# Output, feed-forward and middle-state loads placed further apart, and new delays in the clock that orders a two-layer attention kernel

### What is the reference?

```python
# x: 16 x 2048 x 1024, 16 heads of 64, 8 experts of rank 16, top 2
x = x + attn_a(layernorm(x))     # Wq, Wk, Wv, Wo with biases, head mask
x = x + ffn(layernorm(x))
x = x + attn_b(layernorm(x))     # W_query, W_key, W_val, W_out, no biases
x = x + ffn(layernorm(x))        # the same ffn weights

def attn(x):                     # per sequence and head
    a = softmax(q @ k.T / 8)     # 2048 x 2048
    return (a @ v) @ Wo.T

def ffn(x):
    logits = x @ router_w.T + router_b
    w = softmax(where(logits < second_largest, -1e9, logits))
    return x @ base_w.T + base_b + 2 * sum_e w[e] * (x @ lora_A[e]) @ lora_B[e]
```

### Which lines change?

Three loads are placed otherwise. The feed-forward weights come in eight pieces of half the size, one every four steps of the first pair of pass 1, where four pieces came in 16 steps; `ffn` waits for all eight. The output weights of layer b are placed one piece in four steps within the last pair of pass 2, as soon as the clock has the last `wo` job of pass 1's tiles done, and what is left goes after the pair as before. The middle-state loads of the tail are placed at most one in four steps, where it was up to two. And the clock of the order takes other delays: signal to the next engine 300 ns for 100, signal back to TensorE 140 for 100, switch 96 for 100, exponential 1005 (with 110 more until it is seen) for 1010, value step 250 for 255.

```diff
--- before.py
+++ after.py
@@ -33,7 +33,7 @@
 COST = {"q": 216, "k": 216, "v": 56, "bound": 60, "hT": 60, "wo": 216, "ax": 62, "ffn": 216}
 
 
-SIGNAL, SWITCH, EXP = 100, 100, 1010
+SIGNAL, BACK, SWITCH, EXP, EXP_ENDS = 300, 140, 96, 1005, 110
 EVICT = {"q": 770, "k": 770, "v": 740, "bound": 450, "hT": 1050, "wo": 740, "ax": 360, "ffn": 740}
 TAKES = {"stats": 1750, "rstd": 500, "norm": 920, "route": 1000, "rexp": 300, "axw": 1050, "most": 750,
          "tb": 700, "wset": 1600, "ones": 400, "bo": 2300, "bb": 2300, "blk": 1700, "xload": 6000, "xstore": 0, "xtail": 8000}
@@ -201,28 +201,28 @@
             self.order.append(("evict", (kind, at)))
             end = max(self.clock[by], self.clock["tensor"] + SIGNAL) + EVICT[kind]
             self.clock[by] = end
-            self.done[(kind,) + at] = end + SIGNAL
+            self.done[(kind,) + at] = end + BACK
             self.begun = None
 
     def score(self, n):
         self.add("score", n)
-        t = max(self.clock["tensor"], self.done.get(("exp", n - 2), 0) + SIGNAL)
+        t = max(self.clock["tensor"], self.done.get(("exp", n - 2), 0) + BACK)
         if not self.rowtiled:
             t += SWITCH
         self.rowtiled = True
         self.clock["tensor"] = t + 216
         self.clock["scalar"] = max(self.clock["scalar"], t + 216 + SIGNAL) + EXP
-        self.done[("exp", n)] = self.clock["scalar"]
+        self.done[("exp", n)] = self.clock["scalar"] + EXP_ENDS
 
     def pv(self, n):
         self.add("pv", n)
-        t = max(self.clock["tensor"], self.done[("exp", n)] + SIGNAL)
+        t = max(self.clock["tensor"], self.done[("exp", n)] + BACK)
         if n % 8 == 0 and n:
-            t = max(t, self.done[("sum", n // 8 - 1)] + SIGNAL)
+            t = max(t, self.done[("sum", n // 8 - 1)] + BACK)
         if not self.rowtiled:
             t += SWITCH
             self.rowtiled = True
-        self.clock["tensor"] = t + 255
+        self.clock["tensor"] = t + 250
         if n % 64 == 63:
             self.done[("pair", n // 64)] = self.clock["tensor"]
         if n % 8 == 7:
@@ -335,7 +335,7 @@
             if f:
                 out.append((("ffn", p, t, 0), True))
             elif p == 0:
-                out.append((("wffn", 4), False))
+                out.append((("wffn", 8), False))
         elif kind == "xstore":
             p, t = at
             out.append((("ffn", p, t, 1), False))
@@ -546,6 +546,7 @@
     s.made = 0
     coming = list(range(1, 8 * NP))
     proj = []
+    late = [4, 5, 6, 7]
     s.head = {b: s.in_bank[b][0] for b in range(8)}
     s.banks = (0, 1)
     s.turn = 0
@@ -577,15 +578,16 @@
                     s.add("bst")
                 if (p, h) == (0, 7) and i in (8, 16, 24, 32):
                     s.add("wo_load", i // 8 - 1)
-                if (p, h) == (1, 0) and i in (4, 8, 12, 16):
+                if (p, h) == (1, 0) and i in range(4, 36, 4):
                     s.add("wffn", i // 4)
-                    s.done[("wffn", i // 4)] = s.clock["tensor"] + 8000
+                    s.done[("wffn", i // 4)] = s.clock["tensor"] + 6000
+                if (p, h) >= (2, 7) and p < 3 and late and i % 4 == 0 and ("wo", 1, NT - 1, 1) in s.done:
+                    s.add("wo_load", late.pop(0))
                 if p == 3 and h == 7 and i % 4 == 0:
 
                     while tails and s.ready(tails[0]) is not None and s.ready(tails[0]) <= s.clock["tensor"]:
                         s.small(tails.pop(0))
-                        if tails and tails[0][1] % 2 == 0:
-                            break
+                        break
                 first = (8 * p + h) * 64 + i
 
                 s.score(first)
@@ -610,7 +612,7 @@
                     (s.begun[0],) + s.begun[1]) <= c:
                 s.drain(near, keep=keep)
             if p == 2 and h == 7:
-                for k in range(4, 8):
+                for k in late:
                     s.add("wo_load", k)
     for n in range(STEPS - 2, STEPS):
         s.pv(n)
@@ -1005,7 +1007,7 @@
                 elif kind == "ffn":
                     p, t, f = c
                     src = x2T_at(p, t)
-                    w.wait_ge(d_base, 64)
+                    w.wait_ge(d_base, 128)
                     for i in range(c0, c1):
                         if i < 8:
                             mm = q.matmul(ps, src[:, i * 128:(i + 1) * 128],
@@ -1338,8 +1340,8 @@
                     q.dma_start(out=bstw[:, :], in_=hbst).then_inc(d_ffn, 16)
                 else:
                     w.wait_ge(pv_done, 512)
-                    o = (k - 1) * 2048
-                    q.dma_start(out=basew[:, o:o + 2048], in_=hbase[:, o:o + 2048]).then_inc(d_base, 16)
+                    o = (k - 1) * 1024
+                    q.dma_start(out=basew[:, o:o + 1024], in_=hbase[:, o:o + 1024]).then_inc(d_base, 16)
             elif name == "bst":
 
                 w.wait_ge(d_ffn, 48)
```

### What did one profiled run look like?

How to read it: one execution, slowest core, us unless ns; L and a number is a source line. 1 busy time by engine, 2 the same in 40 slices (tenths; PEclk the granted TensorE clock), 3 DMA queues, 4 the chain that set the end, 5 groups by cost and what they waited for, 6 DMA issues and landing times.

```text
span 2608.8 us, 118247 instructions; the slowest of 8 cores (2591.3 to 2608.8 us)
## 1 busy us (share of the span) xinstructions
PE 2425.8 (93%) x49688; PEld 1508.1 (58%) x49952; DVE 1437.0 (55%) x3304; ACT 2211.0 (85%) x2164; POOL 429.6 (16%) x519
## 2 busy tenths in 40 slices
PE   5999999998999889998999999999899999999897
PEld 3655666655565656665556666655566665666443
DVE  6455555444656565553556655655455555554475
ACT  5899999988899889989888888888888889888731
POOL 3000010001122222011112211121111011101233
PEclk9999999999999999999999999999999999999999
DMA  6222231123333332112033332231422123212644
GB/s 171 55 52 49 54 60 31 27 44 70 67 77 79 81 80 64 32 40 51 20 86 58 72 69 60 56 60 45 99 64 48 45 64 64 64 36 81 156 102 113
DMA packets 238586, 172.58 MB, mean 66 GB/s; under 512 B 203248, under 2 KB 203248, under 8 KB 238064
## 3 DMA queue, kind: packets, MB, share of 16 engines
q0 software_dynamic: 38944, 108.30, 16.0%
q1 hardware_dynamic: 198544, 56.69, 12.7%
q10 hardware_dynamic: 576, 0.02, 0.0%
HBM read 115.95 MB, written 33.55 MB: 57 GB/s over the span
## 4 chain that ended last, share of the span: by engine, by line
PE 86%; ACT 5%; issue 4%; DMA 2%; DVE 1%; DVEq 1%; SPq 0%; POOL 0%; another core or an unknown queue 0%; ACTq 0%; POOLq 0%
PE psO L939 19%; PE psF L975 17%; PE psB L918 13%; PE psA L918 10%; PE psF L971 9%; PE psF L994 7%; PE psF L1011 7%; ACT s_pbuf L1222 5%; PE psF L1003 1%; PE psF L1017 1%; DMA s_tok<-x 1%; DMA s_wow<-wo_b 1%; DMA s_aoT<-s_tok 0%; PE psA L1011 0%; PE psO L994 0%
## 5 line engine op out<-in xcount | busy, mean ns | idle before, releaser
L1222 ACT ACTIVATE s_pbuf<-psB,s_negb 128x1024 bf16<-128x1024 f32 x1024 | 1140.4, 1114 | 265.1 <-PE psO L939 241.0
L1222 ACT ACTIVATE s_pbuf<-psA,s_negb 128x1024 bf16<-128x1024 f32 x1024 | 1134.0, 1107 | 12.4 <-PE psA L918 7.0
L939 PE MATMUL psO<-s_vaug,s_pbuf 64*128 64x65 bf16 x26624 | 560.5, 191 | 8.0 <-issue 5.9
L939 PEld LDWEIGHTS psO<-s_vaug,s_pbuf 64*128 64x128 bf16 x26624 | 535.9, 95 | 29.1 <-issue 10.7
L975 PE MATMUL psF<-s_tok,s_wset 128*128 128x512 bf16 x1992 | 517.0, 384 | 10.1 <-DVE s_qt L1055 5.2
L918 PE MATMUL psB<-s_qt,s_kt 64*128 64x256 bf16 x3328 | 329.5, 276 | 51.5 <-ACT s_pbuf L1222 43.8
L918 PE MATMUL psA<-s_qt,s_kt 64*128 64x256 bf16 x3328 | 326.6, 272 | 18.5 <-issue 1.9
L975 PEld LDWEIGHTS psF<-s_tok,s_wset 128*128 128x128 bf16 x1992 | 163.0, 98 | 233.4 <-issue 100.5
L918 PEld LDWEIGHTS psB<-s_qt,s_kt 64*128 64x128 bf16 x3328 | 98.2, 94 | 331.5 <-issue 314.4
L1108 DVE COPY s_osum<-psO 128x260 f32<-128x260 f32 x256 | 109.7, 429 | 306.6 <-PE psO L939 303.5
L971 PE MATMUL psF<-s_wset,s_tok 128*128 128x128 bf16 x4032 | 269.9, 220 | 1.3 <-issue 1.3
(11 more groups left out here) (216 smaller groups left out, 2209.7 us busy)
## 6 DMA issues: line engine op xcount, KB each, us to landing
s_xr<-x POOLq DMA_DIRECT2D x48, 512.0 KB, 5.4
mid<-s_xr POOLq DMA_DIRECT2D x32, 512.0 KB, 3.4
s_tok<-x SPq DMA_DIRECT2D x16, 512.0 KB, 21.4
s_xr<-mid POOLq DMA_DIRECT2D x16, 512.0 KB, 4.3
y<-s_xr POOLq DMA_DIRECT2D x16, 512.0 KB, 3.6
s_tok<-mid POOLq DMA_DIRECT2D x16, 512.0 KB, 6.8
y<-s_tok POOLq DMA_DIRECT2D x16, 512.0 KB, 3.5
s_wset<-wq_a POOLq DMA_DIRECT2D x16, 256.0 KB, 4.2
```

Source lines behind the costliest of these rows:

```text
L939: mm = q.matmul(psO[:, r * 512 + a * 65:r * 512 + (a + 1) * 65], pbuf[64 * r:64 * r + 64, o:o + 128], vb[64 * r:64 * r + 64, v0 + hh * 65: ...
L1222: q.activation(pbuf[:, (n % RING) * 1024:(n % RING + 1) * 1024], psS[n % 2][:, :], AF.Exp, bias=negb[:, c % 8:c % 8 + 1], scale=0.125).the ...
```

### What were the times without the change?

| | |
|---|---|
| measured, median of 3 | 2609.79 us (2608.19 to 2617.2) |
| the profiled execution | 2610.37 us |
| its span, slowest core (core 4) | 2608.8 us (cores 2591.3 to 2608.8) |
| PE busy | 2425.8 us, 93% |
| ACT busy | 2211.0 us, 85% |
| DVE busy | 1437.0 us, 55% |
| chain that ended last | PE 86%, ACT 5%, issue 4%, DMA 2% |
| share of 16 DMA engines by the software queue | 16.0% |
| `s_tok<-mid` loads (512 KB each) issued in 2330 to 2440 us | 14 of 16 |
| `s_wow<-wo_b` loads (512 KB each) issued in 1780 to 1880 us | 4 of 4, median 12.3 us to landing |

### What happened to the run time?

About level: a run takes 0.49% more time than it did.

The changed kernel took 2626.72 us (median of 8 runs, 2619.16 to 2654.17), the kernel before 2611.82 us in the same comparison. The ratio is 1.0049, with a 95% interval of 1.0036 to 1.0062: slower by about 13 us, where a gain of 16 us was forecast.

What follows compares the result with a forecast made beforehand. The prediction took TensorE to bound the kernel, with only its idle time to be won. Load terms 7.5 + 1.5 + 3 + 2 = 14 us gave 2596, and 2 us for the new delays gave 2594 us, range 2578 to 2609.

Steps and rivals of the forecast that it cites:

- What bounds the kernel: Whole kernel: TensorE, busy 93% of the span and 86% of the chain, is the bound; only its idle time can be won.
- The start of the last pair of pass 3: Middle-state loads there, one in four steps: transpose back near its median gives 7 to 8 us, the clock about 1.5.
- The output weights at the start of pass 3: Four loads going out together lose 3.1 us there; landing inside the pair before, they were counted as 3 us gained.
- The feed-forward weights at the start of pass 1: TensorE busy 4.76 us of 10 there, partly through VectorE held up; spreading counted as 2 us of some 5.
- the step that failed: Order of the whole list: delays matching the chip better take a few 0.6 us waits for ScalarE, 2 us gained.
- The strongest way to the other side: Steps without filler, tail: 50 more 0.6 us waits cost 30 us against 14 gained, 2625 us; slower by over 0.5%: 0.12.

### Why was the prediction wrong?

A pass is one layer on one sequence, numbered 0 to 3. It has eight pairs of heads, numbered 0 to 7, of 64 steps each, with other matmuls as filler between the steps, and the tail is what runs after the last step. Times of a pair or a pass are medians of the 8 cores of one execution.

**The main cause of the outcome is one constant of the clock that lays out the order: the signal to the next engine, raised from 100 to 300 ns.** With that constant alone put back, the kernel took 2604.06 us for the changed kernel's 2626.72; the ratio to the kernel before fell from 1.0049 to 0.9968. The new delays without the new places of the loads took 2633.0 us, ratio 1.0083; the new places without the new delays (called the loads alone below) 2602.61 us, ratio 0.9969. So 8 us came of the 14 that were forecast for the loads.

**What bounds the kernel: right.** The forecast read TensorE as the bound and held that only its idle time can be won. TensorE ran the same 49952 matmuls in both kernels; what could be traced of the gains and losses is waits of TensorE, steps in which it had no filler, and its granted clock after a wait.

**The start of the last pair of pass 3: right in kind, 9 us forecast, 5.6 measured.** Fewer middle-state loads at once were to bring the transpose back to its median of 4 us and clear an 8.2 us wait. With the loads alone the pair went from 91.2 to 85.6 us and the wait on core 4 to 2.9. The transpose did not come back to its median: in the changed kernel it landed after 7.9 us, and with the loads alone after 7.0. The spacing was made in the list, and GpSimd, which issues the loads, does not keep it: three 512 KB loads still went out back to back 1 us ahead of the transposes, where it had been six. That these three are what holds the transpose at 7.9 us is likely and not shown. In the changed kernel the pair gained only 1.9 us, and the new delays without the new places make it 3.4 us longer (94.6).

**The output weights at the start of pass 3: right in kind, 3 us forecast, 5.8 measured.** With the loads alone the first pair of pass 3 went from 84.3 to 78.5 us. The forecast took its size from core 4, where TensorE waited only 1.4 us for the weights. On core 2 it waited 4.2 us and on core 0 5.8, and with the loads alone this wait was gone on all three. The line of core 0 before:

```profile
PE psF L994 <- DMA s_wow<-wo_b: 5.8, 1, 5.8
```

**The feed-forward weights at the start of pass 1: 2 us forecast, none shown.** The start of pass 1 was read as a hole of some 5 us, made in part by the loads and in part by VectorE held up in one instruction, and as one that the faster cores show too. With the loads alone the first pair of pass 1 took 79.9 us for 80.4. On core 7 before, one of the faster cores, the hole is missing (TensorE busy 19.06 of the 20 us from 630 on). The part of VectorE is nearly all of it: on VectorE one multiplication of 4 elements a partition took 5.97 us, while GpSimd ran three bias additions back to back (timelines of both engines in the kernel before, core 4):

```profile
641.16 5.97 DVE L1119 TENSOR_TENSOR s_rec<-s_rec,s_maskb 128x4 f32<-128x4 f32 x1
...
640.82 6.29 POOL L1413 TENSOR_TENSOR s_xr<-s_xr,s_bob 128x1024 f32<-128x1024 f32 x3
```

and in the changed kernel, core 0, where it fell behind them, the same instruction took 0.16 us:

```profile
645.83 0.16 DVE L1121 TENSOR_TENSOR s_rec<-s_rec,s_maskb 128x4 f32<-128x4 f32 x1
...
637.55 6.29 POOL L1415 TENSOR_TENSOR s_xr<-s_xr,s_bob 128x1024 f32<-128x1024 f32 x3 [1.18 <-DMA s_xr<-x]
```

Whether they meet changes from core to core: an instruction of that line took 5.97 us on 6 of 8 cores before, on 2 in the changed kernel, on 5 with the loads alone, and on 3 in a run with the changed kernel's list up to the tail. Before, the pair took 74.6 and 74.7 us on the two cores without it and 79.8 to 82.5 on the six with it. The first pair of pass 1 took 74.4 us in the median of the changed kernel's cores and 80.4 before, and core by core it mostly goes by this (core 7 of the changed kernel took 79.0 us without it). So the 6.8 us that the changed kernel seems to gain in pairs 0 to 2 of pass 1 are mostly this chance. The Trainium skill, "SBUF — State Buffer", section "SBUF: two separate sides", states that VectorE and GpSimd share a port pair as an exclusive lock: a VectorE operation with two SBUF inputs, against a GpSimd operation that reads SBUF, or the GpSimd operation, whichever starts first, has the pair for its whole instruction, and the other blocks. The 5.97 us against 0.16 agree with the blocking; here it lasted until the end of three instructions of GpSimd, not of one.

**The new delays: the step that failed.** They were given 2 us of gain, on the reasoning that a clock nearer to the chip lays out a better order. They cost 22 us by themselves, and with the signal at 100 ns next to nothing of that was left. The signal is added once for every eviction, for every exponential and for every block sum of VectorE; no run separates the three. The jobs of a token tile form a chain: output projection, normalization, transpose, router, expert weights, transpose, feed-forward. Later ends on paper move jobs of this chain to later places. In pair 3 of pass 1 the projections of pair 5 wait for buffers that pair 3 still reads, so that but for some 4 us of value projections this chain is the only filler. There 15 of 32 double steps (two steps, with places for filler between them) came out without filler instead of 10, and a router job stood right behind its transpose and made TensorE wait 0.6 to 5.0 us on the cores looked at; pair 3 took 80.1 us for 76.0, with 6 us less filler. Of that filler 5.5 us moved into pair 4, which took 83.8 us for 78.5. The two pairs took 163.8 us for 154.8. With 100 ns in pass 1 only they took 154.9 again and the kernel 2615.26 us, ratio 1.0012: 10 us of the loss, the largest piece.

**The rest of that step.** In the tail the router of the last tile came right ahead of its feed-forward job instead of ahead of those of the tile before, and TensorE waited 3.5 us for its expert weights, besides 2.0 us for those of an earlier tile; the tail took 120.6 us for 115.4. Pairs 1 to 6 of pass 3 took 4.3 us more and pass 0 3.4 us, with the new delays alone 4.4 and 2.7. With the 300 ns alone put back to 100, those pairs were at 459.0 us for 458.2 before, but pass 0 stayed at 573.3 for 569.6, so its loss comes from the other new delays; pass 2 gained as much from them (616.0 for 619.5). Which job stands wrong in these places was not followed up. With 100 ns in the tail only, which moves the router back, the tail took 118.6 us, and the router waited 5.5 us instead; so that place is part of the loss and not all of it.

**The strongest way to the other side was named at 2625 us,** and the measured 2626.72 is near it, largely by luck. Its start was right: longer delays leave more steps without filler. Its price was not: it counted 50 more waits of 0.6 us for ScalarE and filler pushed into the tail. There were 6 more waits (93 for 87 on the slowest cores), the list has 60 double steps without filler for 57, and no filler moved into the tail. The loss is filler moved from one pair into the next, and jobs that stand too close behind their input. "Slower by over 0.5%" was given 0.12. That was low, since new delays change TensorE's list from the first pass on, while the forecast priced three places of loads and nothing of the list. The range, 2578 to 2609, would have held the loads alone.

### What carries over to other kernels?

A static order made by a greedy clock is not a smooth function of the clock's delays: one constant moved by 200 ns changed where jobs stand all over the list and cost 21 us (ratio 1.0049 against 0.9968), and the others moved with it shifted some 3.5 us from pass 2 to pass 0 and changed nothing in total. When a change touches such constants, lay out both orders, compare filler per step, steps without filler, and the distance of each job from what it waits for, and measure the order apart from everything else in the change; here one part gained 8 us and the other lost 22. And a spacing of loads in the list is one in time only where the engine that issues them waits for the steps. A delay read from one kind of signal should perhaps go to that kind alone; no run tried it.

### What did the runs show of the hardware that was not expected?

A VectorE instruction over 4 elements a partition took 5.97 us instead of 0.16 when it met three GpSimd additions of 2.1 us each, so it seems to have waited for all three and not only for one: it ended at 647.13 us (641.16 + 5.97), they at 647.11 (640.82 + 6.29). On 6 of 8 cores of the kernel before this put some 6 us into one pair of heads, and on core 4 the granted clock of TensorE was 0.88 of full speed in those 10 us.

Two transposes issued 3 us behind the start of six 512 KB loads landed after 12.1 us (median of the two), and issued 1 us behind the start of three such loads after 7.9 us; over the whole run the median was 4.2 and 4.6 us. The DMA share in the 10 us around them was 1.07 and 0.87.

In the kernel before, on core 4, a score ending at 1867.22 us was followed by its exponential at 1867.57, and a projection ending at 1866.90 by its eviction on VectorE at 1867.07. The 300 ns are near the first gap (0.35 us) and far from the second (0.17); ends of matmuls in the trace are modelled, and this is one pair of readings.

```profile
1865.57 1.33 PE L975 MATMUL psF<-s_tok,s_wset 128*128 128x512 bf16 x4
...
1866.83 0.39 PE L918 MATMUL psB<-s_qt,s_kt 64*128 64x256 bf16 x4
...
1867.07 0.69 DVE L1058 CAST s_qt<-psF 128x512 bf16<-128x512 f32 x1 [1.69 <-PE psF L975]
...
1867.57 1.11 ACT L1222 ACTIVATE s_pbuf<-psB,s_negb 128x1024 bf16<-128x1024 f32 x1 [2.35 <-PE psO L939]
```
